# A 4x4 convolution on TensorE with three products per pair of rows, on difference planes by quarters of an image

### Which function is being tuned?

```python
def _gn(v, G=32, eps=1e-5):
    B_, C_, H_, W_ = v.shape
    g = v.reshape(B_, G, C_ // G, H_, W_)
    m = jnp.mean(g, axis=(2, 3, 4), keepdims=True)
    s = jnp.var(g, axis=(2, 3, 4), keepdims=True)
    return ((g - m) / jnp.sqrt(s + eps)).reshape(v.shape)

def _L0_conv_ref(x, gates):                  # IN_CH, OUT_CH, K = 64, 64, 4
    ...
    g = c // 4
    x1 = jnp.pad(x[:, 0 * g:1 * g], ((0, 0), (0, 0), (1, 0), (1, 0)))
    x2 = jnp.pad(x[:, 1 * g:2 * g], ((0, 0), (0, 0), (1, 0), (0, 1)))
    x3 = jnp.pad(x[:, 2 * g:3 * g], ((0, 0), (0, 0), (0, 1), (1, 0)))
    x4 = jnp.pad(x[:, 3 * g:4 * g], ((0, 0), (0, 0), (0, 1), (0, 1)))
    xp = jnp.concatenate([x1, x2, x3, x4], axis=1)
    w_conv = _synthesize_weight(gates)       # (64, 64, 4, 4)
    return jax.lax.conv_general_dilated(xp, w_conv, window_strides=(1, 1), padding=[(1, 1), (1, 1)], ...)

x = x + _L0_conv_ref(_gn(x), L0_conv_gates)              # first stage
x = x + _L1_conv_ref(_gn(x), ...)                        # second stage
```

### What does the change do?

Stage 1 works on quarters: each partition's image is now 64 channels times the two halves of an image, and quarter q is 16 rows of each half. The input of the convolution is loaded once for each tap pair: the 128 partitions are 64 channels times two row pairs, and each holds 17 consecutive rows and one element, of both halves. From the scaled rows DVE makes two planes (even row minus odd row, next even row minus odd row), and the odd rows are the third; each goes to high and low float16 halves as before. Per row pair, the outputs are M0 + M1 and M1 + M2, with the weights w(2j), w(2j) + w(2j+1), w(2j+1). TensorE takes a unit of eight row pairs (four in each half) with 72 matmuls of 128 x 64 weights and 512 columns; the one for the upper half writes PSUM partitions 0 to 63, the next, for the lower half, 64 to 127. DVE adds a unit to the image with four additions. Scaled rows and planes have two buffers, the difference planes in float32 one. The input is padded in HBM, rows outside the image are masked out after scaling, and images are loaded and stored by quarters, in 8 + 2 + 4 DMAs each.

```diff
+RAW = 17 * HW + 1
+EDGE = 2 * HW + 1
+XC = HW * HW + 64
+XPAD = 512
...
-            for si in range(3):
-                for po in range(2):
-                    for pi in range(2):
-                        for t in range(2):
-                            kh = 2 * (si - 1) + pi - po + 2 - t
-                            if 0 <= kh < 4:
-                                last = nc.vector.tensor_copy(
-                                    view(Wt[:], si * 1024 + po * 128 + pi * 64 + t * 16, [[256, 4], [32, 2], [1, 16]]),
-                                    view(Wo[:], t * 32 * 16 + kh * 4, [[1, 4], [256, 2], [16, 16]]))
+            for t in range(2):
+                for j in range(2):
+                    for m in range(3):
+                        taps = [view(Wo[:], t * 32 * 16 + kh * 4, [[1, 4], [256, 2], [16, 16]])
+                                for kh in ((2 * j,), (2 * j, 2 * j + 1), (2 * j + 1,))[m]]
+                        dst = view(Wt[:], m * 512 + t * 32 + j * 16, [[128, 4], [64, 2], [1, 16]])
+                        if m == 1:
+                            last = nc.vector.tensor_tensor(dst, taps[0], taps[1], ALU.add)
+                        else:
+                            last = nc.vector.tensor_copy(dst, taps[0])
...
-        raw = sb("raw", [P, RP, XS_W])
         img = [sb(f"img{b}", [P, RP, HW]) for b in range(2)]
-        xn = [sb(f"xn{b}", [P, 2, RP + 2, FR_W], F16) for b in range(2)]
+        raw = [sb(f"raw{b}", [P, 2, RAW]) for b in range(2)]
+        diff = sb("diff", [P, 2, 16, HW + 1])
+        pl = [sb(f"planes{b}", [P, 3, 2, 16, FR_W], F16) for b in range(2)]
+        edge = sb("edge", [P, 2, EDGE])
         st1 = sb("st1", [P, CH, 6])
         st2 = sb("st2", [P, CH, 6])
         mv = sb("mv", [P, 2])
...
-        psC = ctx.enter_context(nc.psum_tensor("psC", [P, 2, 512], F32))
+        psM = ctx.enter_context(nc.psum_tensor("psM", [P, 2, 3, 512], F32))
...
+        def rows(b, first, phase):
+            return view(img[b][:], (first + phase) * HW, [[2 * HW, 4], [1, HW]])
+        def lines(b, start):
+            return view(raw[b][:], start * HW, [[RAW, 2], [2 * HW, 8], [1, HW + 1]])
+        def plane(b, m, part):
+            return view(pl[b][:], (m * 2 + part) * 16 * FR_W + 1, [[8 * FR_W, 2], [FR_W, 8], [1, HW + 1]])
+        def differences(b, part):
+            return view(pl[b][:], part * 16 * FR_W + 1, [[4 * 16 * FR_W, 2], [FR_W, 16], [1, HW + 1]])
...
+            def load_img(n, q, b):
+                for h in range(2):
+                    sp.dma_start(view(img[b][:], q * 16 * HW, [[1, 16 * HW]], C, C * h),
+                                 dram(xi, XPAD + n * XN + (64 * h + 16 * q) * HW, [[XC, C], [1, 16 * HW]])).then_inc(img_in[b], 16)
+            def load_raw(n, q):
+                until(sp, nlo, n * 4 + q - 1)
+                for g in range(8):
+                    u, t, j = g // 4, g // 2 % 2, g % 2
+                    sp.dma_start(view(raw[q % 2][:], 0, [[RAW, 2], [1, RAW]], 16, 16 * g),
+                                 dram(xi, XPAD + n * XN + (2 * u + t) * 16 * XC + (16 * q + 2 * j - 2 + t) * HW + u - 1,
+                                      [[XC, 16], [64 * HW, 2], [1, RAW]])).then_inc(raw_in[q % 2], 16)
+            def store(n, q, b):
+                sp.wait_ge(added, n * 8 + 2 * q + 2 + CREDIT)
+                for i in range(4):
+                    sp.dma_start(dram(xs, n * XIM + (i * 16 + 4 * q) * HW, [[XP, P], [HW, 4], [1, HW]]),
+                                 view(img[b][:], (16 * q + i) * HW, [[4 * HW, 4], [1, HW]])).then_inc(img_out[q], 16)
+            sp.dma_start(edge[:], a["d_edge"]).then_inc(edge_in, 16)
+            for q in range(4):
+                load_img(0, q, 0)
             sp.wait_ge(pads, 4)
-            prep(0, 0, 0)
-            for j in pairs(sp, N):
-                prep(2 * j + 1, 1, j)
-                post(2 * j, 0)
-                prep(2 * j + 2, 0, j + 1)
-                post(2 * j + 1, 1)
-            prep(N - 1, 1, N // 2 - 1)
-            post(N - 2, 0)
-            post(N - 1, 1)
-            sp.wait_ge(img_out[0], OPEN + 128 * (N // 2))
-            sp.wait_ge(img_out[1], OPEN + 128 * (N // 2))
+            load_raw(0, 0)
+            load_raw(0, 1)
+            for q in range(4):
+                load_img(1, q, 1)
+            def body(n, b, v, before, prep):
+                for q in range(4):
+                    if q < 2:
+                        load_raw(n, q + 2)
+                    elif prep:
+                        load_raw(n + 1, q - 2)
+                    store(n, q, b)
+                    if isinstance(n, int) and n >= N - 2:
+                        continue
+                    if q:
+                        sp.wait_ge(img_out[q - 1], 64 * n + 64)
+                        load_img(n + 2, q - 1, b)
+                if not (isinstance(n, int) and n >= N - 2):
+                    sp.wait_ge(img_out[3], 64 * n + 64)
+                    sp.wait_ge(taken, 2 * n + 3)
+                    load_img(n + 2, 3, b)
+            body(0, 0, 2, None, True)
...
+            def prep(n, q):
+                Q = n * 4 + q
+                b = q % 2
+                until(pool, nlo, Q)
+                if q in (0, 3):
+                    pool.wait_ge(n32, Q + 1)
+                    at = 0 if q == 0 else RAW + 15 * HW
+                    strip = view(raw[b][:], at, [[1, EDGE]])
+                    nc.gpsimd.tensor_tensor(strip, strip, edge[:, q // 3, :], ALU.mult).then_inc(masked, 1)
+                pool.wait_ge(odd_hi, Q + 1)
+                nc.gpsimd.tensor_tensor(plane(b, 1, 1), lines(b, 1), plane(b, 1, 0), ALU.subtract).then_inc(lows, 1)
+                pool.wait_ge(diff_hi, Q + 1)
+                nc.gpsimd.tensor_tensor(differences(b, 1), diff[:], differences(b, 0), ALU.subtract).then_inc(lows, 1)
+                pool.wait_ge(lows, 2 * Q + 2)
+                for u in range(2):
+                    border = view(pl[b][:], 1 if u == 0 else HW + 1, [[FR_W, 96], [1, 1]], C, C * u)
+                    last = nc.gpsimd.tensor_tensor(border, zcol[C * u:C * u + C], zcol[C * u:C * u + C], ALU.add)
+                last.then_inc(nlo, 1)
...
+            def prep(n, q):
+                Q = n * 4 + q
+                b = q % 2
+                if q == 0:
+                    act.wait_ge(coef, n + 1)
+                act.wait_ge(raw_in[b], (n * 2 + q // 2 + 1) * 128)
+                nc.scalar.activation(raw[b][:], raw[b][:], ACT.Identity, bias=co[:, 1:2], scale=co[:, 0:1]).then_inc(n32, 1)
+                act.wait_ge(n32, Q + 1)
+                if q in (0, 3):
+                    act.wait_ge(masked, n * 2 + q // 3 + 1)
+                until(act, conv, 2 * Q - 2)
+                nc.scalar.activation(plane(b, 1, 0), lines(b, 1), ACT.Copy).then_inc(odd_hi, 1)
+                act.wait_ge(diffed, Q + 1)
+                nc.scalar.activation(differences(b, 0), diff[:], ACT.Copy).then_inc(diff_hi, 1)
...
-            def add(n, b, c):
-                dve.wait_ge(conv, OPEN + n * CH + c + 1)
-                rows = img[b][:, 4 * c:4 * c + 4, :].rearrange("p a w -> p (a w)")
-                nc.vector.tensor_tensor(rows, psC[:, c % 2, :], rows, ALU.add).then_inc(added, 1)
-                dve.wait_ge(added, n * CH + c + 1 + CREDIT)
-                last = nc.vector.bn_stats(st2[:, c, :], rows)
-                if c == CH - 1:
+            def prep(n, q):
+                Q = n * 4 + q
+                b = q % 2
+                dve.wait_ge(n32, Q + 1)
+                if q in (0, 3):
+                    dve.wait_ge(masked, n * 2 + q // 3 + 1)
+                until(dve, nlo, Q)
+                for e in range(2):
+                    last = nc.vector.tensor_tensor(view(diff[:], e * 16 * (HW + 1), [[8 * (HW + 1), 2], [HW + 1, 8], [1, HW + 1]]),
+                                                   lines(b, 2 * e), lines(b, 1), ALU.subtract)
+                last.then_inc(diffed, 1)
+            def add(n, b, u):
+                U = n * 8 + u
+                dve.wait_ge(conv, U + 1)
+                even, odd = rows(b, 8 * u, 0), rows(b, 8 * u, 1)
+                nc.vector.tensor_tensor(even, psM[:, u % 2, 0, :].rearrange("p (a w) -> p a w", a=4), even, ALU.add).then_inc(half, 1)
+                nc.vector.tensor_tensor(odd, psM[:, u % 2, 2, :].rearrange("p (a w) -> p a w", a=4), odd, ALU.add).then_inc(half, 1)
+                dve.wait_ge(half, 2 * U + 1)
+                nc.vector.tensor_tensor(even, psM[:, u % 2, 1, :].rearrange("p (a w) -> p a w", a=4), even, ALU.add)
+                dve.wait_ge(half, 2 * U + 2)
+                nc.vector.tensor_tensor(odd, psM[:, u % 2, 1, :].rearrange("p (a w) -> p a w", a=4), odd, ALU.add).then_inc(added, 1)
+            def stat2(n, b, u):
+                dve.wait_ge(added, n * 8 + u + 1 + CREDIT)
+                for e in range(2):
+                    c = 2 * u + e
```

(132 more changed lines are left out.)

111 lines of the change are left out of this document (35 added, 76 removed).

### What does the profiler show before the change?

One profiled execution on the slowest core, in us unless ns is written; L12 is line 12 of the kernel. 1 busy time (PEld: TensorE's weight loads), 2 busy tenths in 40 slices (PEclk: granted clock), 3 DMA queues, 4 the chain that ended last, 5 costly groups with the idle time before them and its releaser, 6 DMA issues.

```text
span 9334.7 us, 192592 instructions
## 1 busy us (share of the span) xinstructions
PE 8136.1 (87%) x68304; PEld 4556.7 (49%) x68304; DVE 5389.2 (58%) x7025; ACT 3771.2 (40%) x5412; POOL 3637.5 (39%) x2637
## 2 busy tenths in 40 slices
PE   1999999999578889898989889898989989898996
PEld 1444444444455555555555555454555555555542
DVE  2222222222467677676767676676767676676762
ACT  0101111110355555555555555555555555555541
POOL 2112212221245444444544444444445454544441
PEclk5999999999799999999999999999999999999998
DMA  7464565453357899998989899998999899999998
GB/s 96 72 106 81 84 108 99 81 90 72 71 144 179 253 258 262 259 258 247 253 258 258 254 255 259 255 257 246 256 257 262 251 259 259 256 258 250 258 299 309
DMA packets 1295356, 1934.06 MB, mean 207 GB/s; under 512 B 113344, under 2 KB 900928, under 8 KB 1277952
## 3 DMA queue, kind: packets, MB, share of 16 engines
q1 hardware_dynamic: 1183872, 1488.38, 65.0%
q10 hardware_dynamic: 110592, 434.16, 14.8%
HBM read 1141.36 MB, written 780.93 MB: 206 GB/s over the span
## 4 chain that ended last, share of the span: by engine, by line
issue 38%; POOL 26%; PE 5%; DVE 2%; DMA 1%; ACT 1%; POOLq 0%; SPq 0%; ACTq 0%; DVEq 0%
POOL gs L878 15%; POOL y L873 7%; POOL xn L867 3%; PE dw L1228 2%; DMA yt<-Y 1%; DVE cw L1036 1%; PE pd L1247 1%; PE pd L1243 0%; PE front L1186 0%; PE mid L1213 0%; DVE g L1091 0%; POOLq L872 0%; PE front L1197 0%; SPq L764 0%; DVE fx L1075 0%
## 5 line engine op out<-in xcount | busy, mean ns | idle before, releaser
L1228 PE MATMUL dw<-ct,cw 128*128 128x363 f16 x18432 | 3225.3, 323 | 0.0
L878 POOL TENSOR_TENSOR gs<-g,gs 128x1104 f16<-128x1104 f32 x768 | 1816.2, 2365 | 2440.9 <-ACT gs L965 2440.9
L1228 PEld LDWEIGHTS dw<-ct,cw 128*128 128x128 f16 x18432 | 1698.3, 99 | 1316.8 <-issue 440.2
L573 PE MATMUL psC<-xn,c_Wc 128*128 (+1 forms) x9216 | 2042.5, 384 | 133.6 <-DVE img L512 89.9
L573 PEld LDWEIGHTS psC<-xn,c_Wc 128*128 128x128 f16 x9216 | 902.4, 98 | 1262.3 <-issue 134.2
L965 ACT ACTIVATE gs<-g 128x1104 f16<-128x1104 f32 x768 | 861.1, 1121 | 1580.4 <-DVE g L1091 1579.2
L873 POOL TENSOR_TENSOR y<-unfolded,y 128x512 f16<-128x512 f32 x752 | 1030.6, 1393 | 1107.5 <-ACT y L953 1107.5
L959 ACT ACTIVATE g<-mid,c_w1g 128x363 f32<-128x363 f32 x2304 | 1175.8, 557 | 586.6 <-PE mid L1213 442.9
L1091 DVE TENSOR_TENSOR g<-dw,g 128x363 f32<-128x363 f32 x2304 | 1193.5, 529 | 375.5 <-PE dw L1228 277.5
L1036 DVE TENSOR_TENSOR cw<-c_tabs,c_cmask 128x1024 f16<-128x1024 f16 x768 | 1348.5, 1756 | 0.0
L512 DVE TENSOR_TENSOR img<-psC,img 128x512 f32<-128x512 f32 x256 | 176.8, 691 | 1580.3 <-PE psC L573 1303.2
(11 more groups left out here) (118 smaller groups left out, 5633.9 us busy)
## 6 DMA issues: line engine op xcount, KB each, us to landing
Gd<-gs ACTq DMA_DIRECT2D x768, 552.0 KB, 7.4
gt<-Gd SPq DMA_DIRECT2D x768, 552.0 KB, 6.0
ct<-Y SPq DMA_DIRECT2D x384, 576.0 KB, 9.1
Y<-y SPq DMA_DIRECT2D x768, 264.0 KB, 9.5
yt<-Y SPq DMA_DIRECT2D x768, 264.0 KB, 8.0
img<-in_x SPq DMA_DIRECT2D x32, 2048.0 KB, 24.4
raw<-in_x SPq DMA_DIRECT2D x64, 1024.0 KB, 18.1
xs<-img SPq DMA_DIRECT2D x128, 512.0 KB, 9.9
```

The lines of the kernel that those rows point to most:

```text
L573: last = nc.tensor.matmul(psC[:, p, :], a["Wc"][:, wi, si * 4 + kw, :], view(xn[b][:], di * (RP + 2) * FR_W + (c * 4 + si) * FR_W + kw, [[ ...
L878: nc.gpsimd.tensor_tensor(gs[S % 3][:, 1], g[S % 2][:], gs[S % 3][:, 0], ALU.subtract).then_inc(glo, 1)
L1228: last = nc.tensor.matmul(dw[:, b, 0:NB], cw[S % 3][:, wi, q, :], view(ct[G % 3][:], s * Y1W + b * NB + (q // 2) * TP + q % 2, [[1, NB]]), ...
```

### How long did it take before?

| | us |
|---|---|
| median of 3 runs (lowest to highest) | 9402.77 (9397.74 to 9408.92) |
| the profiled execution's own time | 9336.85 |
| its span in the trace | 9334.7 |
| its mean granted TensorE clock | 0.947 of full speed |
| busy in the span: PE, DVE, ACT, POOL | 8136.1, 5389.2, 3771.2, 3637.5 |
| first to last start of stage 1's matmuls | 232.9 to 2364.7 |
| longest wait of DVE's adds on an image load, in stage 1 | 20.1 |
| one statistics instruction of 512 elements (lines 505 and 514) | 0.676 and 0.694 |
| one load of half an image for the frames, issue to landing | 18.1 |

### What happened to the run time?

The kernel now needs 5.6% less time.

| | before | after |
|---|---|---|
| median of 4 runs each, us | 9402.55 | 8872.40 |
| lowest to highest, us | 9397.74 to 9408.92 | 8871.85 to 8872.98 |
| ratio, 95% interval | | 0.9436 (0.9419 to 0.9452) |
| span of the traced execution, us | 9334.7 | 8870.8 |
| first to last start of stage 1's matmuls, us | 232.9 to 2364.9 | 190.3 to 1895.0 |

The kernel is 530 us faster by the medians and 464 us by these two traces. The two traces need not be of one chip; a pair of traces from one chip comes as the last experiment.

What follows compares the result with a forecast made beforehand. The prediction took stage 1 to be bound by the chain per quarter, 20 to 22 us, plus 25 us at the image's end: 99 us an image. 9,403 - 569 (544 for 16 images, some 25 at the start) = 8,834 us; range 8,660 to 9,060.

Steps and rivals of the forecast that it cites:

- TensorE falls to about 65 us an image: Stage 1: 576 matmuls an image in overlapping pairs, 118 ns each instead of 220; 127 us falls to about 65.
- TensorE stops being the limit, and the making of the planes (differences, high and low halves, borders) forms a chain: Stage 1: no engine fills the image, but the planes form a chain of 17 us, some 20 to 22 a quarter.
- The two differences cost 4.4 us a quarter: Stage 1, DVE: 8 differences of 2,064 elements an image at about 2.2 us each, 4.4 us in each quarter's chain.
- Loads add a few waits: Stage 1 loads: 17.3 MB an image, near 100 us at the old rate, less with longer packets, so few waits.
- the 99 us predicted: Stage 1: time per image after the change, against 133 us before.
- 16 images at 34 us, and 25 us at the start: Stage 1 saving: 16 x 34 = 544 us, plus some 25 because one quarter, not an image, precedes the first matmul.
- The strongest way to the other side: Stage 1: pairs don't overlap, matmuls keep 220 ns, longer chains add 10 us an image: about 9,480 us; slower 0.04.

Runs made afterwards that it cites:

- the last experiment: Kernel before and changed kernel, both unchanged, run on the same chip for their traces: 9,302.2 and 8,769.0 us.

### Why the prediction of 8,834 us was near and which steps were wrong

The kernel took 8,872 us, 38 above the predicted 8,834, and 530 below the kernel before. The main cause is the one forecast: TensorE was the limit of the first stage, and two matmuls with 64 columns of weights that write different halves of PSUM overlap. With nothing changed but the order, so that neighbours write the same half, a matmul of 512 columns costs 215 ns instead of 122, the period of an image rises from 107.0 to 131.1 us, and the kernel from 8,769 to 9,148 us on the same chip. That is 24.1 of the 26.3 us an image by which the change shortened the stage (133.3 to 107.0); the other 2.2 were not taken apart. The Trainium skill, in "TensorEngine Tiling (Array Packing)", Key Properties, says that different tiles of the array can load weights and multiply in parallel; the trace agrees, at 111 to 122 ns a matmul.

**TensorE falls to about 65 us an image.** The prediction took 118 ns a matmul from the second stage (576 of them are 68 us, not 65). Busy it was 73 (275 us in 400, times 106.5). At full clock a matmul took 111 ns, 64 us an image; the rest is the clock, whose mean in the stage was 0.82. After a gap of 9.8 us the granted clock was 0.50 for some 5 us, and 72 matmuls took 10.2 us instead of 8.0; after a gap of 2.7 us it was 0.50 for some 3 us. The prediction did not count this.

**TensorE stops being the limit, and the making of the planes (differences, high and low halves, borders) forms a chain.** Right in kind: up to the end of the stage TensorE waited 468 us for GpSimd's planes, which waited for ScalarE, which waited for VectorE.

**The two differences cost 4.4 us a quarter.** This step failed. They cost 8.3 us. VectorE alone takes 2.3 us for each of the two, near the 2.2 that the prediction took, though no VectorE row of the kernel before had that rate (its add of 512 elements at 690 ns would give 2.8). But GpSimd's subtraction for the low half of the odd rows ran at the same time, and the engines took turns: about 4.5 + 4.0 us. When GpSimd was made to wait until the differences were done, the two took 4.53 us and the kernel fell from 8,769 to 8,678 us. In the kernel before, VectorE's adds had one operand in PSUM, and none took more than 0.69 us beside a busy GpSimd. The Trainium skill, in "SBUF — State Buffer", section "SBUF: two separate sides", states that a VectorE instruction with two SBUF inputs and a GpSimd instruction that reads SBUF share a port pair, which the one that starts first holds for the whole instruction. The trace agrees: even a one-element product of two SBUF operands took 3.44 us and ended with GpSimd's subtraction, while the adds that read PSUM stayed at 0.68 us under it.

**Loads add a few waits.** This step failed too. The prediction had the right figure in hand, "near 100 us" for 17.3 MB at the old rate, and argued it down by longer packets. The packets became 17 times longer for the rows (8,708 bytes for 512), and the rate of the busy DMA engines stayed: 93 GB/s at a share of 0.55 before, 162 at 0.95 after, about 170 GB/s for a full share in both (an estimate from these rows). A row of 8,708 bytes, in a load that reaches 16 partitions, took 1.07 us. Loaded to 64 partitions at a time, the same bytes took 0.68 us a row, the share fell to 0.79, and the period to 94.3 us from 102.1 (both with GpSimd's wait added). With half the rows, still to 16 partitions, the period was 94.6 us too, and a row took 0.93. So with the two failed steps mended the period is below the 99 us predicted, and with them it was 106.5; what the wide loads would give without the added wait was not tried. Starts on a 256-byte boundary changed nothing (8,765 us). That the few partitions make the rows slow is likely and not shown, as the wide loads are also fewer and read HBM in another order. The Trainium skill, in "SBUF — State Buffer", section "Door 1: The DMA port swizzle", has partitions 0 to 15 on 4 ports and 0 to 63 on 8, with a measured 104 and 196 GB/s. From the rows' times, 16 engines move 8,708 bytes each in 1.07 us, 130 GB/s, and in 0.68 us, 205 GB/s (estimates); the order is that of the page, and both are somewhat higher. Why they are higher no run here shows.

**16 images at 34 us, and 25 us at the start.** Measured on one chip, the stage gave 16 x 26.3 = 421 us, not 544. The start gave 47, not 25. The prediction argued that one quarter rather than an image is prepared before the first matmul. From the request for the rows to the first matmul it took 25 us less, which fits, though the quarter was not tested alone. Another 22 us came from a cause that the prediction left out: the rows are requested at 129.0 us and not at 150.8, because GpSimd has less to clear first and the load of the first image no longer stands in between. And 65 us came from behind the stage, which the prediction left out too: 18 because less of the last image is left to store at the end and stage 2 starts sooner, and 46 in stage 2 itself, without a cause that the runs show; two executions of the kernel before on one chip differ by 25. The sum was close by luck, because these errors cancel: 123 us too much for the stage, 87 too little for the rest.

**The strongest way to the other side**, that pairs would not overlap and the kernel reach 9,480 us, did not happen. (Its terms, 127 us of TensorE and 10 more an image, give 9,462: 9,403 + 16 x 3.7.) Even with the pairs taken apart the kernel took 9,148 us on a chip where the kernel before took between 9,276 and 9,302. The longer chain then hides under TensorE: TensorE waited for planes only 4.9 us an image and for the moments 7.3, and the period was 131.1 us, below the old 133.3.

### What carries over to other kernels?

When a change takes the limiting engine out of the way, size the next limits with the rates of the new access, not of the old one: two SBUF operands on VectorE beside a busy GpSimd (8.3 us where 4.5 would do alone) and loads of 16 partitions each (1.07 us a row against 0.68) cost more than any row of the old kernel showed. A DMA share near 1 says that the engines are occupied, not that they move bytes at their rate (162 GB/s at 0.95 here, 181 at 0.79 with wide loads), so compare the time of one packet before blaming the bytes. Where two engines exclude one another, move the instruction into the other's idle time: here one added wait was worth 91 us, in a single run of each. And when a sum comes out right, check its terms: here two large errors cancelled.

### What did the runs show of the hardware that was not expected?

- Two float32 SBUF operands of 2,064 elements take VectorE 2.3 us alone and up to 6.1 us when GpSimd's subtraction of 3.99 us runs; the reverse was seen as well (6.01 us for GpSimd at 942.14, when VectorE had started at 942.01).
- The time of a DMA row of 8,708 bytes was 1.07 us in loads that reach 16 partitions, with the HBM start aligned or not, 0.93 us in such loads with half the rows, and 0.68 us in loads that reach 64. The last also differ in number and order, and these were not taken apart.
- After a gap of 9.8 us TensorE ran at 1.2 GHz for about 5 us, and 72 matmuls took 2.2 us more than the next 72. Short gaps cost too: in one trace of the changed kernel each of the 15 gaps of 2.3 to 3.3 us was followed or met by about 3 us at 1.2 GHz, in the other trace two such gaps (2.6 and 2.7 us) were not. The mean granted clock of the stage fell from 0.97 to 0.82.
- The kernel before took 9,276 to 9,302 us on one chip, 9,336 on another, and 9,398 to 9,409 in the first runs, a spread of 1.4%, while the period of stage 1 is the same within 0.1 us in its two traces (within 0.5 for the changed kernel); times of different chips are not to be subtracted.
